# An audio tower on one core: TensorE's steps grouped behind common waits, and the last three quads' GpSimd steps on VectorE and ScalarE

**Profile.** One profiled execution on the slowest core, in us unless ns is written; L12 is line 12 of the kernel. 1 busy time (PEld: TensorE's weight loads), 2 busy tenths in 40 slices (PEclk: granted clock), 3 DMA queues, 4 the chain that ended last, 5 costly groups with the idle time before them and its releaser, 6 DMA issues.

```text
span 1026.4 us, 39079 instructions
## 1 busy us (share of the span) xinstructions
PE 928.4 (90%) x16312; PEld 608.0 (59%) x16312; DVE 855.5 (83%) x1867; ACT 742.0 (72%) x2295; POOL 770.6 (75%) x1152
## 2 busy tenths in 40 slices
PE   3688999999999999999999999999999999989710
PEld 3255566666676666666666666666666666656510
DVE  3445688899989999899999998999989999997742
ACT  0345788788878888788878887888878788876400
POOL 2331335489887888789878888788878888988896
PEclk9679899999999999999999999999999999999955
DMA  6201111011111111111011111111100000001000
GB/s 191 71 1 39 39 39 40 10 38 36 42 42 44 44 43 44 44 43 38 19 37 40 43 43 44 44 44 43 43 14 13 7 10 13 13 14 23 7 8 11
DMA packets 40927, 36.45 MB, mean 36 GB/s; under 512 B 27312, under 2 KB 30512, under 8 KB 40752
## 3 DMA queue, kind: packets, MB, share of 16 engines
q1 hardware_dynamic: 40656, 33.96, 11.9%
q0 software_dynamic: 96, 0.00, 0.0%
HBM read 25.08 MB, written 3.08 MB: 27 GB/s over the span
## 4 chain that ended last, share of the span: by engine, by line
PE 58%; DVE 31%; POOL 6%; ACT 2%; issue 1%; DMA 1%; SPq 0%; POOLq 0%; DVEq 0%; ACTq 0%
DVE pu L1445 8%; DVE mx L1442 7%; PE psum L685 7%; PE psum L695 7%; PE psum L774 7%; PE psum L703 4%; PE psum L723 4%; PE psum L800 3%; PE psum L789 3%; PE psum L606 3%; PE psum L627 3%; PE psum L619 3%; DVE ct L1453 2%; PE psum L677 2%; DVE xt L1358 2%; PE psum L759 2%
## 5 line engine op out<-in xcount | busy, mean ns | idle before, releaser
L1131 ACT ACTIVATE pu<-psum,mx 128x94 f32<-128x94 f32 x512 | 165.3, 357 | 15.6 <-DVE mx L1407 15.5
L1181 ACT ACTIVATE pT<-psum 96x512 f32<-96x512 f32 (+1 forms) x224 | 131.9, 603 | 53.0 <-PE psum L774 53.0
L464 POOL TENSOR_TENSOR pu<-pu,pr 128x752 f32<-128x752 f32 x96 | 137.4, 1445 | 21.0 <-DVE pr L1417 21.0
L501 POOL TENSOR_TENSOR st<-st,neg_half 128x12 f32<-128x12 f32 x64 | 145.5, 2273 | 5.0
L774 PE MATMUL psum<-ident_w,pu 128*96 128x128 f32 (+1 forms) x896 | 136.1, 282 | 1.4 <-ACT pu L1175 0.4
L774 PEld LDWEIGHTS psum<-ident_w,pu 128*96 128x96 f32 (+1 forms) x896 | 96.5, 135 | 55.3 <-issue 48.8
L1407 DVE TENSOR_REDUCE mx<-psum 128x8 f32<-128x752 f32 x96 | 89.9, 938 | 40.1 <-PE psum L685 39.9
L1445 DVE TENSOR_TENSOR pu<-psum,mx 128x1536 f32<-128x1536 f32 (+2 forms) x96 | 117.5, 1224 | 3.3
L1442 DVE TENSOR_REDUCE mx<-psum 128x16 f32<-128x1536 f32 (+2 forms) x96 | 115.0, 1198 | 3.5 <-PE psum L759 3.4
L800 PEld LDWEIGHTS psum<-gx,ct 128*128 128x128 f32 x768 | 92.9, 191 | 40.6 <-issue 34.1
L1131 ACT ACTIVATION_READ_ACCUMULATOR pu<-psum,mx 128x1 f32 x512 | 115.3, 225 | 0.0
(11 more groups left out here) (179 smaller groups left out, 2305.6 us busy)
## 6 DMA issues: line engine op xcount, KB each, us to landing
xs<-in_x SPq DMA_DIRECT2D x64, 375.0 KB, 3.8
vb<-va SPq DMA_DIRECT2D x32, 128.0 KB, 2.2
out_h<-ho SPq DMA_DIRECT2D x128, 16.0 KB, 1.4
out_h<-ho SPq DMA_DIRECT2D x128, 7.5 KB, 1.4
vc<-va SPq DMA_DIRECT2D x96, 16.0 KB, 1.9
gx<-in_L_ffn_gate_w SPq DMA_DIRECT2D x16, 0.2 KB
fc<-in_L_ffn_fc_w SPq DMA_DIRECT2D x12, 1.0 KB
fc<-in_L_ffn_fc_b SPq DMA_DIRECT2D x12, 0.1 KB
```

The costliest lines, as they stand in the source:

```text
L464: pool.tensor_tensor(p, p, bcast(pr[:, j, :, :].rearrange("p a b -> p (a b)"), 2, NTOK), ALU.mult).then_inc(at_normed, 1)
L501: pool.tensor_tensor(st[:, k, 3, :], st[:, k, 2, :], neg_half[:, 0:NJ * NH], ALU.pow).then_inc(rstd, 1)
L1131: ins = act.activation(pu[:, j, par, hp, 0:NTOK], psum[:, (low, high)[par], NTOK * hp:NTOK * hp + NTOK], ACT.Exp, bias=mx[:, j, par, hp:hp ...
L1181: act.activation(pT3[j][:, f - (0, 4, 6)[i], :, :, :].rearrange("p e b t -> p (e b t)"), psum[0:rows, bank, :], ACT.Copy).then_inc(p_copie ...
```

**Starting point.**

| | before |
|---|---|
| median of 3 runs | 1029.25 us (1027.72 to 1029.93) |
| the profiled execution: its time, its span | 1028.16 us, 1026.4 us |
| TensorE busy | 928.4 us, 90% of the span |
| VectorE busy | 855.5 us, 83% |
| GpSimd busy | 770.6 us, 75% |
| ScalarE busy | 742.0 us, 72% |
| one of the 896 transposes of attention weights on TensorE (L774), mean | 0.282 us |
| chain that ended last, shares by engine | TensorE 58%, VectorE 31%, GpSimd 6%, ScalarE 2% |

**Computes.**

```python
h = tok(x, ...)                                   # x: 128 x 64 x 750, windows of 8 pooled by a softmax -> h: 128 x 94 x 64
h = h + attn(_layernorm(h), Q, K, VO)             # 8 heads, rank 32, softmax over the 94 tokens
h = h + ffn(_layernorm(h), ...)                   # _L0_ffn_ref

def ffn(x, ...):                                  # 4 heads n, 4 experts e, d = 16
    sx = jnp.einsum('bsh,ndh->bnsd', x, hl_w) + hl_b[None, :, None, :]
    pad = sx == 0
    q, k, v = ...                                 # from sx by wq, wk, wv
    scores = jnp.einsum('bnesd,bntd->bnest', q, k) * d ** 0.5 + causal
    att = jax.nn.softmax(scores, axis=-1)
    qkv = jnp.einsum('bnest,bntd->bnesd', att, v)
    qkv = jnp.where(pad[:, :, None], 0.0, qkv)
    out = jnp.transpose(qkv, (0, 1, 3, 2, 4)).reshape(b, nh, s, ne * d)
    gs = jax.nn.softmax(jnp.einsum('bnsf,nef->bnse', out, gate_w) + gate_b[None, :, None, :], axis=-1)
    mixed = jnp.einsum('bnsed,bnse->bnsd', out.reshape(b, nh, s, ne, d), gs)
    resid = sx[jnp.arange(nh), jnp.arange(nh)]
    hn = layernorm(mixed + resid, ln_g, ln_b)
    fx = jnp.transpose(hn, (0, 2, 1, 3)).reshape(b, s, h).reshape(b, s, nh, d)
    pm = fx == 0
    hx = jax.nn.relu(jnp.where(pm, 0.0, fx @ fc1_w.T + fc1_b))
    hx = jnp.where(pm, 0.0, hx @ fc2_w.T + fc2_b)
    fout = layernorm(hx + fx, fnorm_g, fnorm_b).reshape(b, s, h)
    fg = jax.nn.softmax(fout @ fgate_w.T, axis=-1)
    return (fout.reshape(b, s, nh, d) * fg[..., None]).reshape(b, s, h)
```

**Change tried.** All engines' loops are reordered, the PSUM banks are given out anew, and the loop has one more round of four iterations. In TensorE's loop the waits of two or three neighbouring steps are put together ahead of the first of them, so that the later steps follow with no wait of their own: in the steady loop 34 groups of steps with waits ahead of them become 24. For quads 29 to 31 (TAIL = 29) the multiplications by the norms' factors, scales and shifts, the residual, the head's product and the last products leave GpSimd for VectorE, and the squares leave it for ScalarE; GpSimd keeps the gate steps and the powers (L501) of all quads.

```diff
...
+        TAIL = 29
...
+        fx_made_late = sem("fx_made_late")
+        fo_made_late = sem("fo_made_late")
+        z_made_late = sem("z_made_late")
+        hm_made_late = sem("hm_made_late")
+        ho_made_late = sem("ho_made_late")
+        y_sq_late = sem("y_sq_late")
+        z_sq_late = sem("z_sq_late")
+        y_mul_late = sem("y_mul_late")
+        z_mul_late = sem("z_mul_late")
...
+                    if exists(g - 5, TAIL):
+                        if exists(g - 5, TAIL):
+                            pool.wait_ge(y_mul, g - 4)
+                        norm_affine(g - 5, 0, fx_made, "j h", fx[:, :, 0:96].rearrange("p h (j c) -> p j h c", c=32))
+                    if exists(g - 6, TAIL):
+                        pool.wait_ge(z_rstd, 2 * g - 10)
+                        scale(1, z_mul)
...
+                    if exists(g - 4, NQUAD):
+                        pool.wait_ge(g_inv, 2 * g - 6)
+                        gate_weight(g - 4)
...
-                        power3(g)
+                        pool.wait_ge(y_eps, g - 3)
+                        norm_power(g - 4, 0, y_rstd)
+                    if exists(g - 4, TAIL):
+                        pool.wait_ge(y_rstd, 2 * g - 6)
+                        scale(0, y_mul)
...
+                    if exists(g - 5, NQUAD):
+                        pe.wait_ge(s_shifted0, 2 * g - 8)
+                    if exists(g - 8, NQUAD):
+                        if exists(g - 8, TAIL):
+                            pe.wait_ge(fx_made, 2 * g - 14)
+                        if TAIL <= g - 8 < NQUAD:
...
+                    if exists(g - 5, NQUAD):
+                        score3((v + 1) % 2, 1, 1)
+                    if exists(g - 8, NQUAD):
+                        turn_rest(fx[:, :, :], 0, r1_fxt)
...
+                        pe.wait_ge(at_xT, g - 1)
                         if exists(g - 5, NQUAD):
                             pe.wait_ge(p_copied, 7 * g - 34)
-                        elif g - 4 == 0:
-                            pe.wait_ge(f_resid, 1)
+                        elif exists(g - 4, NQUAD):
+                            pe.wait_ge(at_added, g - 3)
+                        elif exists(g - 3, NQUAD):
+                            pe.wait_ge(at_q, 4 * g - 11)
+                    if exists(g - 5, NQUAD):
+                        score3((v + 1) % 2, 2, 3)
+                    if exists(g - 2, NQUAD):
+                        project(v % 2, 0, 1, 7)
...
+                    if exists(g - 6, NQUAD):
+                        turn_c(0, 2)
+                    if g - 4 == 0:
+                        make_w2(5)
+                    if exists(g - 1, NQUAD):
+                        turn(g - 1, 1, 0)
...
-                        front_pair(1, 1, 2)
+                        front_turn(7)
+                    if exists(g - 8, NQUAD):
+                        layer2(1)
+                    if exists(g - 5, NQUAD):
+                        pe.wait_ge(s_shifted2, 2 * g - 8)
+                        turn_p3(3, 6)
...
-                        elif exists(g - 6, NQUAD):
+                        front_pair(0, 7, 1)
+                        front_pair(1, 5, 0)
+                    if exists(g - 1, NQUAD):
+                        pool_x(g - 1, 6)
...
+                    if exists(g - 2, NQUAD):
+                        score(v % 2, 0, 3, 4)
+                    if exists(g - 5, NQUAD):
+                        mix3((v + 1) % 2, 2, 5)
...
+            def norm_square_late(k, sq):
+                act.activation(ysq[:, k, :], yc[:, k, :], ACT.Square).then_inc(sq, 1)
...
+            def norm_affine_late(g, k, done, order, dst):
+                y = yc[:, k, :].rearrange("p (a d) -> p a d", d=HD)
+                dve.tensor_tensor(y, y, bcast(gam[:, k, :], 1, NJ * NH), ALU.mult).then_inc(done, 1)
+                dve.wait_ge(done, 2 * (g - TAIL) + 1)
+                y = yc[:, k, :].rearrange("p (" + order + " c) -> p " + order + " c", c=32, h=2)
+                dve.tensor_tensor(dst, y,
+                                   bcast(bcast(bet[:, k, :], 1, y.shape[2]), 1, y.shape[1]), ALU.add).then_inc(done, 1)
+
+            def residual_late():
+                z = ft[:, :].rearrange("p (h c) -> p h c", h=2)
+                dve.tensor_tensor(z, z, fx[:, :, 0:96], ALU.add).then_inc(z_made_late, 1)
+
+            def head_mul_late(p):
+                dve.tensor_tensor(hm[:, :, :, :], bcast(fo[:, p, :].rearrange("p (j f) -> p j f", j=NJ), 2, NH), bcast(wfg[:, :, :], 1, NJ),
+                                   ALU.mult).then_inc(hm_made_late, 1)
+
+            def finish_late(g, p, half):
+                dve.tensor_tensor(fe[:, :, :], fe[:, :, :], bcast(fr[:, :], 2, NH), ALU.mult).then_inc(ho_made_late, 1)
+                dve.wait_ge(ho_made_late, 3 * (g - TAIL) + 1)
+                o = fo[:, p, :].rearrange("p (a d) -> p a d", d=HD)
+                dve.tensor_tensor(o, o, bcast(fe[:, :, :].rearrange("p j n -> p (j n)"), 2, HD), ALU.mult).then_inc(ho_made_late, 1)
+                dve.wait_ge(ho_made_late, 3 * (g - TAIL) + 2)
+                dve.wait_ge(out_done[p], 8 * 16 * half)
+                dve.tensor_tensor(ho[:, p, :], fo[:, p, :], hj[:, g % HRING, :], ALU.add).then_inc(ho_made_late, 1)
+
+            def scale_late(k, mul):
+                y = yc[:, k, :].rearrange("p (a d) -> p a d", d=HD)
+                dve.tensor_tensor(y, y, bcast(st[:, k, 3, :], 2, HD), ALU.mult).then_inc(mul, 1)
+
...
+                    if TAIL <= g - 12 < NQUAD:
+                        if TAIL <= g - 12 < NQUAD:
+                            dve.wait_ge(z_mul_late, g - 40)
+                        norm_affine_late(g - 12, 1, fo_made_late, "h j", fo[:, v % 2, :].rearrange("p (j h c) -> p h j c", j=NJ, h=2))
+                    if exists(g - 6, NQUAD):
+                        sums(g - 6, 2)
+                        dve.wait_ge(at_normed, 3 * g - 17)
...
+                    if TAIL <= g - 11 < NQUAD:
+                        dve.wait_ge(t_made, g - 10)
+                        residual_late()
...
+                    if TAIL <= g - 13 < NQUAD:
+                        dve.wait_ge(fl_inv, 2 * g - 24)
+                        finish_late(g - 13, (v + 1) % 2, (g - 13) // 2)
...
+                    if TAIL <= g - 10 < NQUAD:
+                        dve.wait_ge(y_rstd, 2 * g - 18)
+                        scale_late(0, y_mul_late)
...
```

More of the change, by code:

```diff
@@ L396, in quad @@
                         load(g + 3 + 6)
[L397 to L401, removed]
+            for q in range(-1, 12):
                 quad(q)
@@ new lines, in quad @@
+                    if exists(g - 4, NQUAD):
+                        pool.wait_ge(g_weight, 2 * g - 6)
+                        gate_mul(v % 2)
+                    if exists(g - 6, TAIL):
+                        if exists(g - 6, TAIL):
+                            pool.wait_ge(fo_made, 2 * g - 10)
+                        head_mul(v % 2)
+                    if exists(g, NQUAD):
+                        pool.wait_ge(at_summed0, g + 1)
+                        norm_p(0)
+                        pool.wait_ge(at_summed1, 2 * g + 2)
+                        norm_p(1)
+                        pool.wait_ge(at_summed2, g + 1)
+                        norm_p(2)
@@ L596, in _ @@
-            for q in range(-1, 11):
+            for q in range(-1, 12):
                 quad(q)
@@ new lines, in quad @@
+                    if exists(g, NQUAD) and (g) % 4 == 0:
+                        if exists(g - 6, NQUAD):
+                            pe.wait_ge(c_copied, 3 * g - 17)
+                        elif exists(g - 3, NQUAD):
+                            pe.wait_ge(at_exped, 3 * g - 7)
+                        tok_score(g, 6)
+                    if exists(g - 6, NQUAD):
+                        turn_c(2, 0)
+                    if exists(g - 1, NQUAD):
+                        if exists(g - 5, NQUAD):
+                            pe.wait_ge(s_shifted1, 2 * g - 8)
+                        elif exists(g - 1, NQUAD) and (g - 1) % 4 == 0:
+                            pe.wait_ge(tok_ready, ((g - 1) // 4) + 1)
+                        elif exists(g - 3, NQUAD):
+                            pe.wait_ge(at_maxed1, 2 * g - 4)
+                        else:
+                            pe.wait_ge(x_scaled, 3 * g - 4)
+                        turn(g - 1, 0, 2)
@@ new lines, in quad @@
+                    if exists(g - 5, NQUAD):
+                        pe.wait_ge(s_shifted1, 2 * g - 8)
+                        if exists(g - 8, NQUAD):
+                            pe.wait_ge(r1_hx, g - 7)
+                        elif exists(g - 6, NQUAD):
+                            pe.wait_ge(c_guarded, 3 * g - 15)
+                        else:
+                            pe.wait_ge(at_exped, 3 * g - 7)
+                        if exists(g, NQUAD) and (g) % 4 == 0:
+                            pe.wait_ge(tok_shifted, ((g) // 4) + 1)
+                        elif exists(g - 6, NQUAD):
```

(129 more changed lines are left out.)

754 lines of the change are left out of this document (304 added, 450 removed).

**After the run.** Change in run time: -1.6%.

| | before | after |
|---|---|---|
| median | 1028.77 us (1027.72 to 1029.93, 4 runs) | 1011.87 us (1010.24 to 1013.26, 4 runs) |
| ratio, 95% interval | | 0.9836 (0.9820 to 0.9851) |
| the profiled execution: its time, its span | 1028.16 us, 1026.4 us | 1013.26 us, 1011.5 us |
| TensorE busy | 928.4 us | 917.5 us |
| VectorE busy | 855.5 us | 881.7 us |

What follows compares the result with a forecast made beforehand. The prediction took TensorE to bound the steady loop and GpSimd the end. From 1029 us it subtracted 14 for the loop and 28 for the end, giving 987 us, 966 to 1008 in 8 cases of 10.

Steps and rivals of the forecast that it cites:

- Step 1: Steady loop: TensorE sets the pace, busy 394.57 of 400 us at full granted clock, VectorE next at 374.04.
- Step 2: TensorE's loop: a wait delays the next weight load, about 0.08 us per border; ten fewer in 32 quads give at most 26 us.
- Step 3: Steady loop: common waits end with their latest condition and VectorE leaves 6%, so half the gain is counted, -14 us.
- strongest way to the other side: Loop: TensorE waits 1 us more in each of 32 quads, losing 32 us, giving 1033 us; slower had chance 0.06.
- Step 4: End: GpSimd alone sets the time; moving its work leaves the last quad's chain, 35 us from about 962 instead of 64, -28 us.
- Step 5: Start of the kernel: it keeps its work, so no gain was counted there.

**Why the prediction was wrong.**

The forecast was 987 us, from 966 to 1008, out of 1029; 1011.87 us was measured, against 1028.77 before (ratio 0.9836, 0.9820 to 0.9851). The direction was right, the size was not. The measured gain has one main cause: the elementwise steps of the last three quads run on VectorE and ScalarE beside GpSimd. With these steps alone put back on GpSimd the kernel took 1024.72 us, and the stretch from the last quad's attention output to the end took 98.1 us, against 84.6 with the move and 98.8 before the change. Two terms kept the rest of the forecast away. The loop, here the stretch from the fifth quad's attention output to the last one's, became 8.4 us longer in place of 14 shorter: fewer waits saved nothing, and a VectorE step came to lie beside a GpSimd step that blocks it. And the end gave 14.2 us in place of 28. The start became shorter, which nothing in the forecast foresaw, and about made up for the loop.

**Step 1, TensorE sets the pace of the loop: right for before, too simple for after.** TensorE was busy 394.57 of 400 us and VectorE 374.04. VectorE's margin of 6% was counted only as a discount on the gain; that a VectorE step could become slower, and TensorE wait for what stands behind it, was not among the terms.

**Step 2, a wait ahead of a step of TensorE costs about 0.08 us, because the next weight load can't run ahead, so ten fewer per quad save up to 26 us, 14 counted: wrong.** With nine pairs of common waits taken apart again, each step behind its own conditions, the kernel took 1011.25 us, and the loop 761.5 us against 761.6. The 0.08 us were real, but belong to another thing. The row that they were read from was a border from transposes with 128 x 128 weights to matmuls with 64 x 32 weights; the row where the load ran 0.32 us ahead (L677) stood between matmuls with equal 64 x 128 weights. The part of TensorE's array that the weights take is called its tile here; weights of 128 x 96 behave as 128 x 128. Two borders tell wait and tile apart. In the trace of before, transposes (L774) are followed by other transposes (L606) that have a wait of their own:

```profile
557.33 0.60 PE L774 MATMUL psum<-ident_w,pu 128*96 128x128 f32 x4
557.66 0.36 PEld L606 LDWEIGHTS psum<-ident_w,xs 128*128 128x128 f32 x3
557.77 0.38 PE L606 MATMUL psum<-ident_w,xs 128*128 128x128 f32 x2
```

The load runs 0.11 us ahead of the first matmul, wait or no wait, and four transposes take 557.77 - 557.33 = 0.44 us. In the trace of after, matmuls with 64 x 32 weights are followed by ones with 32 x 32 weights without a wait between them, and there the load starts only with its matmul, at 534.73, 0.61 us after the end of the load before it. So the load runs ahead where the tile of the array stays, and does not where it changes; met waits have no part in it. The Trainium skill, "TensorEngine Tiling (Array Packing)", Key Properties, says that a change of the tiling mode drains TensorE; these traces agree, with about 0.09 us for a border: at most borders in the middle of the loop the next step starts 0.16 us ahead of the modelled end of the last one where the tile stays, and 0.07 us ahead where it changes. Putting waits together leaves such borders as they are. The new order does have fewer of them, 25.5 per quad in place of 30.4, but TensorE's busy time per quad stayed at 27.8 us, so what that is worth in sum is not shown.

**Step 3, VectorE's margin absorbs the new order: this is where the loop lost its 8.4 us, or most of them.** The forecast had a loss of 1 us per quad in the loop as its strongest way to the other side; a loss came, of 0.44 us per quad in the middle of the loop. VectorE's mask of the hidden layer reads two tiles from SBUF. After the change it begins while GpSimd's product of the attention weights runs, stands until that ends, and takes 1.33 us in three quads of four in place of 0.36; in the fourth, with no GpSimd step beside it, it takes 0.42 (smallest, median and largest in ns, before and after):

```profile
L1488 DVE SCALAR_TENSOR_TENSOR hxm<-fxT,hx x32: 359/361/1956, 193.2 to 1002.8; 128x256 f32<-128x256 f32 x32
```

```profile
L1559 DVE SCALAR_TENSOR_TENSOR hxm<-fxT,hx x32: 374/1330/1719, 180.1 to 991.8; 128x256 f32<-128x256 f32 x32
```

The softmax step behind it comes later, and TensorE's transposes of its result with it. With a reduction with one SBUF input in the mask's place the loop took 754.2 us, 1.1 us more than before the change, and the kernel 1000.29 us (ratio 0.9711, 0.9673 to 0.9748). With the mask kept and put behind the softmax step, where no GpSimd step runs beside it, it took 0.42 us, and with the mask's condition also taken out of the common wait that it shared with other transposes, the loop took 753.1 us, as before the change, and the kernel 1007.34 us (ratio 0.9795, 0.9745 to 0.9846, which overlaps the changed kernel's, so the loop's length carries this). So the meeting explains most of the loop's loss: in the middle of the loop 0.32 of 0.44 us per quad came back. The rest stays open. A wait of TensorE for VectorE ahead of the second softmax's scores, 0.43 us per quad, which the trace of before doesn't have, stayed in this kernel as in the changed one. The Trainium skill, "SBUF — State Buffer", Who interferes with whom, says that a VectorE instruction with two SBUF inputs contends with a GpSimd instruction that reads SBUF, and that one of them blocks until the other ends. The trace agrees: the mask ended 0.27 us after GpSimd's product, and the reduction, with one input, took 0.41 us with that product beside it and without. Before the change the same mask met GpSimd's head product, and GpSimd was the one that stood (2.12 us in place of 1.82), while the mask kept its 0.36 us.

A first theory for the loop failed: that this wait of 0.43 us was its bottleneck, from too little TensorE work between two uses of the same four PSUM banks. With VectorE's statistics moved out of that stretch, and GpSimd's step behind them with them, the wait fell to 0.28 us, others grew, and the kernel took 1022.68 us.

**Step 4, the end falls by 28 us: the mechanism was right, the size half.** GpSimd was the limit there, and taking steps from it brought 14.2 us; but the chain of the last quad was estimated at 35 us from 962 us on, in place of 64 (29 less, counted as 28), and ended 49.5 us after that, at 1011.5. It can't start before ScalarE's last copy of the expert attentions (oc), which the gate reads. That copy began at 972.82 us in the trace of before

```profile
972.82 0.45 ACT L1185 ACTIVATE oc<-psum 128x336 f32<-128x336 f32 x1 [1.11 <-PE psum L800]
```

and at 968.06 us after, where GpSimd took the first gate step of this quad only at 972.36:

```profile
968.06 0.45 ACT L1215 ACTIVATE oc<-psum 128x336 f32<-128x336 f32 x1 [0.44 <-PE psum L816]
...
972.36 0.53 POOL L490 TENSOR_TENSOR gn<-oc,r 128x192 f32<-128x192 f32 x1
```

So 6.5 us of the 14.5 missing are the start, set too early (968.5 - 962, the end of the copy), and 8.0 are a chain of 43.0 us from there to 1011.5 in place of 35. GpSimd was not free either: it still has the late steps of the quad ahead of the last three, the gates and all powers, and from 959.20 to 975.42 us it is busy 15.60 of 16.22 us, on the chain that ended last. Behind that the chains of the last two quads run one behind the other. In the fixed orders of the engines (lines are those of the changed kernel) the last quad's products for the sum of the experts stand behind two powers of earlier quads on GpSimd, and that sum (L1524) behind the earlier quad's second layer (L1563) on VectorE, where it starts at 982.37, 1.75 us after its products are ready. And TensorE, nearly idle by then, has a granted clock of 0.50, the lower of its levels (1.2 GHz). No run changes these orders or the clock alone; what each is worth is read from the trace. The chain of waits after, from the first-norm powers of one quad (L514) to those of the next (start us, us, what):

```profile
973.13 2.29 POOL st L514
...
976.65 0.70 PE psum L821 x2
...
977.81 1.24 PE psum L825 x2
...
979.49 0.64 DVE hxm L1559
...
980.17 1.18 PE psum L829 x4
...
981.37 0.36 DVE ft L1563
...
982.44 1.06 DVE yc L1524
...
985.44 2.29 POOL st L514
...
988.95 0.70 PE psum L821 x2
```

From the transposes L821 of one quad to those of the next it is 988.95 - 976.65 = 12.3 us, all of it on the chain. TensorE's three small steps in it take 0.70 + 1.24 + 1.18 = 3.1 us; in the loop, at a granted clock of 1.00, the same three steps take 0.44 + 0.60 + 0.58 = 1.6 us.

**Step 5, the start keeps its work, so its time stays: missed, by 9.2 us in the profile.** The kernels with the new order reached the fifth attention output at 162.6 to 166.7 us, the one before at 174.5. The windows from the first instruction to the fifth attention output, before

```profile
0.00:174.40 174.40, 139.44 (x2076) 87.91 (x2076) 101.26 (x237) 97.67 (x328) 58.15 (x109) 0.88 0.21 58
```

and after:

```profile
0.00:165.30 165.30, 135.69 (x2109) 86.64 (x2110) 101.08 (x237) 97.87 (x329) 59.03 (x111) 0.89 0.25 70
```

TensorE is idle 5.4 us less (35.0 and 29.6) and busy 3.7 us less. The granted clock is not the main part: its mean is 0.88 and 0.89, so the time short of the full clock is 0.12 x 174.4 = 21 and 0.11 x 165.3 = 18 us, an estimate from these rows. It is low in different stretches: from 67 to 75 us it was 0.50 before and 0.60 after, with TensorE busy all through, from 82 to 95 us 1.00 before and 0.78 after. Which of the reorderings of the start brings the gain was not tried and stays open.

The sum in the profile: -9.2 at the start, +8.4 in the loop, -14.2 at the end, -14.9 of the span; the forecast had 0, -14 and -28. That start and loop nearly cancel is chance.

**What to carry to other kernels.**

When an order changes on two engines, look for VectorE steps with two SBUF inputs and see what GpSimd runs beside them in the new order: the same step took 0.36 or 1.33 us here, and which engine pays decides whether it costs anything. Before a pause between TensorE's steps is put down to a wait, compare it with a border that has a wait and equal tiles, and with one that has none and a change of tile. A common wait is free while its conditions are old and becomes a cost as soon as one of them moves: here 0.25 us per quad. When the last quads' work is spread over more engines, redo the chain from the row that it starts at, with the order of every engine on it: here it started 6.5 us later than thought and was 8.0 us longer.

**What the runs showed of the hardware that was not expected.**

Where a two-input VectorE step and a GpSimd step meet, which start is recorded first doesn't settle who stands: before the change GpSimd's head product is recorded from 558.98 us, 0.07 us ahead of the mask at 559.05, and yet the mask took 0.36 us, as beside other steps, and GpSimd's step took 2.12 in place of 1.82. When VectorE's step began 0.39 us after GpSimd's (550.64 against 550.25), VectorE stood.
